# Graph layers by counting sorts: one packed value in the second sort, shared counts, and the last chunk's mean ahead of an update

### Which function is being tuned?

```python
h = relu(layernorm(x))
x = x + segment_sum(h[src], dst, N) @ W0.T + b0        # layer 0
h = relu(layernorm(x))
s = tanh(h @ W_in + b_in)                              # layer 1
deg = clip(segment_sum(ones, dst, N), 1)
for _ in range(12):
    agg = segment_sum(s[src], dst, N) / deg
    diff = tanh(gelu(agg @ W1 + b1) @ W2 + b2)
    s = s + (diff - relu(clearance) * s) * 0.5
out = x + s
```

### What does the change do?

There are four edits. (1) In the second sort a step has 50 columns, without the unused one, and the columns of the two chains now stand next to each other in pairs; the two values are packed into one 16-bit code (`code16`), which is carried alone and taken apart again after the sort by three DVE instructions on 800 elements. The two memsets of the padded tables are gone. (2) `counts` goes over the steps once, and per step and half does two triangular products for the first chain and one identity product for the second, which starts from the first chain's totals; the first chain's base is added at the end by one product on ACT's copy. Both sorts use it. (3) `weights_scaled` is split: the small scale instructions stay after chunk 1, the four that split the weights move to after chunk 3. (4) In each time step but the last, `mean(6)` goes ahead of `update(5)`.

```diff
-        C2 = GROUPS * (KT + 1)
-        U1, U2 = 2 * GROUPS, 2 * (KT + 1)
+        C2 = GROUPS * KT
+        U1, U2 = 2 * GROUPS, 2 * KT
...
+        def chain_1(step, chain, half):
+            a, b = 2 * (13 * chain + PAIR1[half]) * KT, 2 * (13 * chain + PAIR1[half + 1]) * KT
+            return step[:, a:b]
+
+        def chain_2(step, chain, half):
+            return pairs(step, CLASSES)[:, PAIR2[half]:PAIR2[half + 1], :, chain]
...
-        PAIR1, PAIR2 = (0, 7, 13), (0, 7, 13)
+        PAIR1, PAIR2 = (0, 7, 13), (0, 13, KT)
...
-        TAB1 = ((6, 0, 9), (7, 9, 18), (0, 18, GROUPS))
-        TAB2 = ((0, 0, 8), (1, 8, 16), (2, 16, 24), (3, 24, KT))
-        USES1, USES2 = U1, 2 * KT
+        TAB1 = ((6, 0, 10), (7, 10, 20), (0, 20, GROUPS))
+        TAB2 = ((0, 0, 16), (1, 16, KT))
...
-                            lo, hi = cut[half] * 2 * n, cut[half + 1] * 2 * n
-                            nc.scalar.activation(v[:, chain * cut[2] * 2 * n + lo:chain * cut[2] * 2 * n + hi],
-                                                 ps[banks[chain][half]][:, 0:hi - lo], ACT.Copy).then_inc(s_basec, 1)
+                            nc.scalar.activation(places(v, chain, half), places_in(banks[chain][half], places, half),
+                                                 ACT.Copy).then_inc(s_basec, 1)
...
-                    for v, (tab, shift) in enumerate(((tab_low, 0.0), (tab_mid, -1.0))):
-                        nc.scalar.activation(tab[:, lo * CLASSES:hi * CLASSES].rearrange("p (k j) -> p k j", j=CLASSES),
-                                             sorted_of[:, :, v, :], ACT.Copy, bias=shift).then_inc(q_tabc, 1)
+                    nc.scalar.activation(tab_code[:, lo * CLASSES:hi * CLASSES], ps[b][:, 0:(hi - lo) * CLASSES], ACT.Copy)\
+                        .then_inc(q_tabc, 1)
...
-                link(nc.vector.memset(key_a, 0.0))
-                nc.vector.memset(mid16, 0.0).then_inc(q_key, 1)
-                dve.wait_ge(q_key, 1)
...
-                link(nc.vector.scalar_tensor_tensor(low16, key16, -float(P), key_a, ALU.mult, ALU.add))
                 for lo, hi in ((0, 4), (4, 8), (8, 13)):
...
                 dve.wait_ge(q_oh, STEPS_2)
-                values(class_oh, class_val, C2, CLASSES, (low16, mid16), q_val)
+                link(nc.vector.scalar_tensor_tensor(key_low, key16, -float(P), key_a, ALU.mult, ALU.add))
+                link(nc.vector.scalar_tensor_tensor(code16.bitcast(I16), key_low, float(P), mid16, ALU.mult, ALU.add))
+                values(class_oh, class_val, C2, CLASSES, (code16,), q_val)
                 own_counts(class_oh, STEPS_2, V2N, v2, q_basec, q_v, q_prod)
...
                 dve.wait_ge(s_lo0, 2)
-                dve.wait_ge(q_tabc, 2 * len(TAB2))
+                dve.wait_ge(q_tabc, len(TAB2))
+
+                link(nc.vector.tensor_scalar(tab_high.bitcast(I16), tab_code.bitcast(I16), 0x7F80, None, ALU.bitwise_and))
+                link(nc.vector.scalar_tensor_tensor(tab_mid, tab_code.bitcast(I16), -1.0, tab_high.bitcast(I16),
+                                                    ALU.add, ALU.subtract))
+                link(nc.vector.tensor_scalar(tab_low, tab_high.bitcast(I16), 1.0 / P, -float(CODE0 // P), ALU.mult, ALU.add))
...
+                def counts(oh, steps, n, banks, v, places, s_oh, s_base, s_basec):
+
+                    for i in range(steps):
+                        pe.wait_ge(s_oh, i + 1)
+                        step = oh[:, i * n:(i + 1) * n]
                         for half in range(2):
...
+                            for ch in range(2):
+                                last = nc.tensor.matmul(places_in(banks[0][half], places, half), tri, places(step, ch, half),
+                                                        start=(i == 0 and ch == 0), stop=(i == steps - 1 and ch == 1))
+                            if i == steps - 1:
+                                last.then_inc(s_base, 1)
...
+                            nc.tensor.matmul(places_in(banks[1][half], places, half), eye, places(step, 0, half),
+                                             start=(i == 0), stop=False)
+                    for half in range(2):
+                        pe.wait_ge(s_basec, half + 1)
+                        nc.tensor.matmul(places_in(banks[1][half], places, half), eye, places(v, 0, half),
+                                         start=False, stop=True).then_inc(s_base, 1)
...
                     if c == 1:
+                        weights_scales()
+                    if c == 3:
                         weights_scaled()
...
                     before_tanh(t, NCH - 2)
+                    mean(t, NCH - 1)
                     update(t, NCH - 2)
-                    mean(t, NCH - 1)
                     split_hidden(t, NCH - 1)
```

More of the change, by code:

```diff
@@ L11 @@
 I32 = mybir.dt.int32
+I16 = mybir.dt.int16
 P = 128
@@ L169, in graph_layers_kernel @@
         key_a, key_e, key_q = (in_rdeg(C2) for _ in range(3))
-        key16, low16, mid16 = (in_rdeg(C2, F16) for _ in range(3))
+        key_low = key_e
+        key16, code16, mid16 = (in_rdeg(C2, F16) for _ in range(3))
         v2.append(rdeg[:, 0:V2N // 2].bitcast(F16))
@@ L333, in _, with copy_base @@
                         act.dma_start(piece_tile(x_all, piece), piece_rows(x, piece)).then_inc(s_xall, 16)
-                def copy_base(banks, cut, n, v, s_base, s_basec):
+                def copy_base(banks, v, places, s_base, s_basec):
                     for chain in range(2):
@@ L437, in values @@
                     for v, values16 in enumerate(v16):
-                        for half in range(2):
-                            a, b = half * columns // 2, (half + 1) * columns // 2
+                        for a, b in ((0, columns // 4 * 2), (columns // 4 * 2, columns)):
                             nc.vector.tensor_tensor(pairs(val[:, (v * columns + a) * n:(v * columns + b) * n], n),
@@ L549, in _ @@
                 pe.wait_ge(s_tri, 1)
-                def counts(oh, steps, n, banks, cut, s_oh, s_base):
-                    for chain in range(2):
+                def counts(oh, steps, n, banks, v, places, s_oh, s_base, s_basec):
+                    for i in range(steps):
+                        pe.wait_ge(s_oh, i + 1)
+                        step = oh[:, i * n:(i + 1) * n]
                         for half in range(2):
-                            lo, hi = cut[half] * 2 * n, cut[half + 1] * 2 * n
-                            out_bank = ps[banks[chain][half]][:, 0:hi - lo]
-                            for i in range(steps):
-                                if chain == 0 and half == 0:
-                                    pe.wait_ge(s_oh, i + 1)
-                                for ch in range(2):
-                                    at = (2 * i + ch) * cut[2] * 2 * n
-                                    last = nc.tensor.matmul(out_bank, tri, oh[:, at + lo:at + hi],
-                                                            start=(i == 0 and ch == 0),
-                                                            stop=(chain == 0 and i == steps - 1 and ch == 1))
-                            if chain == 1:
-                                pe.wait_ge(s_eye, 1)
-                                for i in range(steps):
-                                    at = 2 * i * cut[2] * 2 * n
-                                    last = nc.tensor.matmul(out_bank, eye, oh[:, at + lo:at + hi], start=False,
-                                                            stop=(i == steps - 1))
-                            last.then_inc(s_base, 1)
@@ new lines, in counts @@
+                            for ch in range(2):
[3 more added lines that the diff above has]
+                                last.then_inc(s_base, 1)
+                            if i == 0 and half == 0:
+                                pe.wait_ge(s_eye, 1)
```

62 lines of the change are left out of this document (36 added, 26 removed).

### What does the profiler show before the change?

The page is one execution under the profiler, slowest core; times in us unless marked ns, Lnnn a source line. Parts: engine busy times, 40 slices in busy tenths (PEclk is TensorE's granted clock), DMA queues, the critical chain, the costliest instruction groups (busy, mean ns, idle before and its releaser), DMA issues.

```text
span 1378.6 us, 21694 instructions
## 1 busy us (share of the span) xinstructions
PE 1254.9 (91%) x9350; PEld 735.8 (53%) x9350; DVE 910.0 (66%) x1327; ACT 327.5 (24%) x701; POOL 9.4 (1%) x20
## 2 busy tenths in 40 slices
PE   3766557789999999999999999999999999999997
PEld 2633545545655555555555555555555555555555
DVE  8999999965446566564756656566554756656555
ACT  0500348835531111111112111111111112111112
POOL 2000000000000000000000000000000000000000
PEclk9678989999999999999999999999999999999998
DMA  3000000021100000000000000000000000000100
GB/s 116 2 1 8 2 1 1 2 70 46 35 1 1 1 1 1 0 1 1 1 1 1 1 1 1 0 1 1 1 1 1 1 1 1 1 1 1 48 22 26
DMA packets 11989, 13.98 MB, mean 10 GB/s; under 512 B 2006, under 2 KB 10486, under 8 KB 11510
## 3 DMA queue, kind: packets, MB, share of 16 engines
q1 hardware_dynamic: 10520, 11.99, 2.7%
q10 hardware_dynamic: 1374, 0.61, 0.2%
HBM read 7.70 MB, written 4.89 MB: 9 GB/s over the span
## 4 chain that ended last, share of the span: by engine, by line
PE 64%; DVE 10%; ACT 2%; issue 2%; DVEq 0%
PE psum L871 49%; PE psum L919 7%; PE psum L929 7%; DVE work L1219 1%; DVE work L1260 1%; DVE work L1239 1%; DVE work L1232 1%; DVE state L1262 1%; DVE agg L1212 1%; ACT work L1062 1%; DVE parts L1264 1%; DVE work L1217 1%; DVE work L1229 1%; PE psum L883 0%; ACT work L1017 0%
## 5 line engine op out<-in xcount | busy, mean ns | idle before, releaser
L871 PE MATMUL psum<-adj,parts 128*128 128x512 f16 (+3 forms) x4508 | 876.5, 351 | 3.8 <-PEq L674 2.1
L871 PEld LDWEIGHTS psum<-adj,parts 128*128 128x128 f16 x4508 | 437.0, 98 | 388.8 <-issue 4.5
L1062 ACT ACTIVATE work<-work 128x512 f32<-128x512 f32 (+2 forms) x85 | 49.2, 579 | 581.9 <-DVE work L1239 581.9
L1212 DVE TENSOR_TENSOR agg<-psum,rdeg 128x512 f32<-128x512 f32 (+3 forms) x85 | 52.4, 616 | 193.1 <-PE psum L871 191.5
L1057 ACT ACTIVATE work<-psum,b_col,gelu_scale 128x512 f32<-128x512 f32 (+2 forms) x170 | 113.9, 720 | 239.6 <-PE psum L919 239.6
L1232 DVE SCALAR_TENSOR_TENSOR work<-work,mlp_scale 128x512 f16<-128x512 f32 (+2 forms) x170 | 117.0, 688 | 6.0
L929 PEld LDWEIGHTS psum<-w_half,work 128*128 128x128 f16 x1800 | 107.3, 98 | 22.0 <-issue 7.1
L919 PE MATMUL psum<-work,w_half 128*128 128x512 f16 (+2 forms) x510 | 111.5, 355 | 7.8 <-DVE work L1219 7.0
L929 PE MATMUL psum<-w_half,work 128*128 128x128 f16 x1800 | 114.9, 220 | 2.9 <-DVE work L1232 2.2
L1229 DVE TENSOR_SCALAR work<-work,mlp_scale 128x512 f16<-128x512 f32 (+2 forms) x170 | 76.4, 449 | 61.1 <-PE psum L929 38.9
L1239 DVE SCALAR_TENSOR_TENSOR work<-psum,out_unscale,rows 128x512 f32<-128x512 f32 (+2 forms) x85 | 58.1, 684 | 45.9 <-PE psum L929 45.9
(11 more groups left out here) (164 smaller groups left out, 725.0 us busy)
## 6 DMA issues: line engine op xcount, KB each, us to landing
x_scratch<-parts SPq DMA_DIRECT2D x1, 1600.0 KB, 5.2
parts<-x_scratch SPq DMA_DIRECT2D x1, 1600.0 KB, 6.6
rdeg<-rdeg_scratch SPq DMA_DIRECT2D x1, 1568.0 KB, 7.5
work<-x_scratch SPq DMA_DIRECT2D x4, 256.0 KB, 2.8
x_scratch<-work SPq DMA_DIRECT2D x4, 256.0 KB, 2.0
work<-x_scratch SPq DMA_DIRECT2D x3, 192.0 KB, 2.4
x_scratch<-work SPq DMA_DIRECT2D x3, 192.0 KB, 1.8
state<-in_L_gnn_W SPq DMA_DIRECT2D x2, 128.0 KB, 2.1
```

The lines of the kernel that those rows point to most:

```text
L871: last = nc.tensor.matmul(bank_of(n)[:, 0:width(c)], parts[:, at:at + D], adj[:, k * NP + cols(c).start:k * NP + cols(c).stop], start=(k = ...
```

### What were the times without the change?

| | |
|---|---|
| median of 3 runs | 1379.04 us (1378.48 to 1380.32) |
| the profiled execution: its own time | 1380.3 us |
| its span, first to last instruction | 1378.6 us |
| PE busy | 1254.9 us (91%) |
| DVE busy | 910.0 us (66%) |
| ACT busy | 327.5 us (24%) |
| mean granted clock of PE | 0.968 of full speed |

### Did it help?

Run time went down by 1.6%.

The changed kernel takes **1357.12 us**, the median of four runs (1355.45 to 1358.58), against 1379.68 us for the kernel before in the same comparison (1378.48 to 1380.48). The ratio is 0.9837, with a 95% interval of 0.9819 to 0.9854: faster by 22.6 us. The forecast was 1359.3, a gain of 19.7. The profiled run took 1355.45 us, its span is 1353.7 us, 24.9 shorter than that of before.

A forecast was written before the change was run, and what follows sets the result against it. DVE's queue bounds the kernel while the graph is sorted, later only where PE waits. Terms sum to -19.7 from the profiled 1380.3, giving 1360.6, less 1.3 to the median: 1359.3 us; own range 1357 to 1362.5, 80% range 1355.5 to 1366.5.

The forecast's parts named there:

- The hinge: Second sort: shorter values pay only if the count banks are ready as much earlier; shortening values alone would win 0.6 us.
- The gain of the values: Second sort on DVE: two value instructions of 20800 elements replace four, taking 10.97 us instead of 22.81; -11.8 us.
- The rival of late counts: Second sort: step-two reads make 78 count products cost 0.33 us each, running sums wait 7.5 us; 1366.8 us, 8 in 100.
- The cover: Second sort: counts finish at 94.4, 4 us ahead of the values, so the values' gain counts in full.
- casts: Second sort: with the two memsets gone, casts start at about 70.85 instead of 71.56; -0.7 us.
- running sums: Second sort on DVE: 25 instructions after the values have 64 elements fewer each; -0.8 us.
- rows: Second sort: eleven row one-hots shrink by 256 of 6656 elements, -1.5, and PE's share loses 0.5; together -2.0 us.
- The first sort: Its counts are shared too, but DVE already comes from the values without a wait; 0 us.
- The tail: End of the second sort: three added DVE instructions of 800 elements unpack the values; +2.2 us, bounds 1.4 and 3.1.
- The weights: Four weight instructions move behind chunk 3, where DVE waits for PE anyway; -1.3 us.
- The loop: Time steps: the earlier mean of chunk 6 removes PE's wait at its projection, 11 times 0.51; -5.6 us.
- the rival that the stall only moves: Time steps: DVE is late for the hidden split, so PE waits at the down projection instead; 1364.9 us, 7 in 100.

The follow-up runs named there:

- e1: The changed kernel with the count products in the old order, bank after bank, 130 of them; 1363.38 us, ratio 0.9892 to the kernel before.
- e2: The kernel before with the shared counts alone, 80 products, keeping two values and 52 columns; 1379.12 us, ratio 0.9998 to the kernel before.
- e5: The changed kernel with the four weight-splitting instructions back after chunk 1; 1357.52 us, ratio 0.9844 to the kernel before.
- e0: The changed kernel measured once more, unaltered, as base for the follow-ups; 1356.91 us, ratio 0.9842 to the kernel before.
- e7: The changed kernel with 32 unread products keeping PE busy ahead of the first adjacency tile; 1356.98 us, ratio 0.9837 to the kernel before.
- e9: The changed kernel with eight unread products behind the last degree products, ahead of layer 0; 1359.71 us, ratio 0.9861 to the kernel before.
- e8: The changed kernel with both e6's later subtraction and e7's 32 products; 1354.29 us, ratio 0.9825 to the kernel before.
- e6: The changed kernel with part of the layer norm's subtraction moved behind the 25 tiles; 1356.49 us, ratio 0.9832 to the kernel before.

### Why was the prediction right?

**The hinge held.** The gain of the values counted in full because the counts came earlier too. e1 takes the shared counts away and the wait of 8.04 us appears at the place named; e2 gives them alone and nothing moves. The rival of late counts needed 0.33 us a product throughout. That pace was there only at the start, for some 15 products instead of the ten that I allowed; from then on it was 0.177. The cover was 2.6 us instead of 4, enough. With the same counts in the old order (e1) it was short by 8.04. The Trainium skill (SBUF — State Buffer, the note on cachelines in the section on Door 1) asks for two hits in a line of 16 bytes for full bandwidth; the step of two has four, and the 2.26 columns a ns agree. The rank products of the earlier trace rows, with two hits and half the rate, still do not.

**The sort's other terms** came within 0.1 us each: casts 0.71 for 0.7, running sums 0.83 for 0.8, rows 1.97 for 2.0, each against the profiled execution of before. The rows came so near with the higher clock in before and the lower in the change; with the lower in both they would give some 1.0 more, as shown above. The first sort gave 0 as forecast: its last products start at 68.46 and 68.47. The casts into every second column cost nothing extra (1.00 for three). **The tail** cost 1.83 instead of 2.2: the instructions on integers that have one input took 0.37 each, where I had scaled 0.58 from a row with f32 output; the one with two inputs took the 0.99 forecast. The page cited for it (the Trainium skill, VectorE: DVE Perf Modes, The perf-mode tier table), four 16-bit elements a cycle, gave 1.8 and agrees.

**The weights** brought 1.42 for 1.3 in the trace, and e5 takes 1.43 back; in the times it is too small to be seen.

**The loop is the term that was mis-sized:** "11 times 0.51, -5.6". The mechanism is as forecast, with 1.3 us spare for the mean (forecast 1.4) and 0.62 for the hidden split (0.8), and the rival that the stall only moves is refuted: the step is 0.68 us shorter and the list of PE's waits in the loop is empty. But it gave 7.5 us, since I took the idle time of the list for the cost of the stall; the distance from product to product, 5.83 then and 5.15 now, would have told it. That is 1.9 of the 2.3 us by which the edits gave more than forecast (22.0 for 19.7); the tail is most of the rest. The 7.5 lies outside the 5.0 to 5.6 that the forecast's own range of 1357 to 1362.5 was made with. The median of 1357.12 is 0.12 us inside that range, and e0's 1356.91 is just outside. What kept it there is the 1.5 us allowed at the lower end for a term better than its row, so the mechanism was foreseen, and that the number fell into the narrow range was partly luck.

**What stays open** is when the clock falls behind the gap before layer 0. The same gap of 2.13 us stands in all traces, and neither busier PE ahead of it (it fell in e7 and e9, and not in e8) nor an earlier start (it fell in e6, and not in e8) decides it. The times of the change stand in two groups, near 1355.5 and 1358.6. Their spans, 1353.7 to 1353.9 and 1356.0, are 2.1 to 2.3 us apart, which this drop (1.4 to 1.7) and the 0.6 us at the last projection would give; the rest of the 3.1 lies outside the span. But the execution profiled is of the first group, so this is not shown.

### What carries over to other kernels?

When an edit shortens one of two chains that end together, look up what the other chain still needs: here the shared counts alone brought nothing, the packed value without them 4 of 12 us. Price a stall of a pipelined engine by the distance between the instructions on both sides of it, with and without, not by the idle time that a list shows. Reorder the last instructions of a loop body by who waits for them: moving four short instructions ahead of four others gave a third of the gain.

### What did the runs show that I had not expected?

A listed idle time of 0.51 us of PE cost 0.68, eleven times; that products otherwise overlap by 0.17 us fits the difference. Products put ahead of a sequencer's wait of 2.13 us delay the wait by their own length (e9), and PE's clock can fall to 0.50 behind it, with 1.4 to 1.7 us lost in the next 55 products, as it did in 6 of the 13 profiles. Keeping PE at the 2.4 GHz level before the adjacency tiles (e7) took only 0.6 to 0.9 us off that stage, since DVE, not PE, sets its pace from the fourth tile on.
